# Attention with fused routing: a tile's scatters issued one, two and one inside the next head

## What was changed

In a head, `pool_head` issued the four scatters of tile n-2 after its last addition. Now the head issues those of tile n-3 instead: one after `weights`, two after `norm_root`, one after `route`. The wait for the slot numbers of tile n-3 moves to before `weights` and stands once. The first head that scatters is head 3. Behind the last full head (head 10) tile 8 is scattered at once, in the place where it was before. The loop over heads runs three times instead of four, with the remaining heads written out.

```diff
-            def scatter(r, par, ks=range(TOPK)):
-
-                held_wait(pool, slots_ready, r + 1)
+            def scatter(r, par, ks=range(TOPK), held=False):
+
+                if not held:
+                    held_wait(pool, slots_ready, r + 1)
                 for k in ks:
...
-            def pool_head(n, par, old=True, prep2=True):
+            def pool_head(n, par, old=True, prep2=True, rows=True):
 
                 pool.wait_ge(oacc_ready, n)
                 head_v(n + 1, 1 - par)
+                if rows:
+                    held_wait(pool, slots_ready, n - 2)
                 if old:
                     weights(n - 2)
+                if rows:
+                    scatter(n - 3, 1 - par, (0,), held=True)
                 if prep2:
                     norm_root(n + 2)
+                if rows:
+                    scatter(n - 3, 1 - par, (1, 2), held=True)
                 route(n - 1)
+                if rows:
+                    scatter(n - 3, 1 - par, (3,), held=True)
                 root_var(n - 1)
                 root_ms(n - 1)
                 base_add(n - 1)
-                if old:
-                    scatter(n - 2, par)
...
-            pool_head(1, 1, old=False)
+            pool_head(1, 1, old=False, rows=False)
+            pool_head(2, 0, rows=False)
             before = step.n
-            with pool.Fori(0, 4) as i:
+            with pool.Fori(0, 3) as i:
                 for p in (0, 1):
                     step.rebase(i * (2 * POOL_STEPS) + (before + POOL_STEPS * p))
-                    pool_head(i * 2 + (2 + p), p)
+                    pool_head(i * 2 + (3 + p), 1 - p)
                     assert step.n == POOL_STEPS, step.n
-            step.rebase(before + 8 * POOL_STEPS)
+            step.rebase(before + 6 * POOL_STEPS)
+            pool_head(NT - 3, 1)
             pool_head(NT - 2, 0, prep2=False)
+            scatter(NT - 4, 0)
```

## The computation

```python
h = jnp.concatenate([h, txt], axis=1)                      # 1536 tokens x 192
h = h + attn(layernorm(h))     # each of 12 heads is made from one 128-token tile: row blocks of q, v
h = h + ffn(layernorm(h))
# in ffn:
t = rmsnorm(x, norm_scale)
g = t @ gate_w.T + gate_b
top_vals, top_idx = jax.lax.top_k(g, 4)
route_w = softmax(top_vals)
out = sum over the 4 experts of route_w * expert(t)
```

## Where the time went without the edit

| what | value |
|---|---|
| time, median of 3 runs (lowest to highest) | 722.36 us (719.88 to 722.68) |
| the profiled execution's own time | 719.95 us |
| its span, first to last instruction | 718.2 us |
| busy in the span: PE, DVE, ACT, POOL | 629.7, 409.8, 384.9, 351.9 us |
| mean granted TensorE clock, share of full speed | 0.949 |
| stretch 252 to 480 us (the heads): span, PE, ACT, DVE, POOL busy | 228.0, 199.9, 183.6, 124.7, 116.6 us |
| scatters (L606): count, busy, mean | 48, 49.6 us, 1034 ns |

### One profiled run, no edit

One profiled execution on the slowest core, in us unless ns is written; L12 is line 12 of the kernel. 1 busy time (PEld: TensorE's weight loads), 2 busy tenths in 40 slices (PEclk: granted clock), 3 DMA queues, 4 the chain that ended last, 5 costly groups with the idle time before them and its releaser, 6 DMA issues.

```text
span 718.2 us, 17242 instructions
## 1 busy us (share of the span) xinstructions
PE 629.7 (88%) x4927; PEld 429.5 (60%) x4928; DVE 409.8 (57%) x1420; ACT 384.9 (54%) x733; POOL 351.9 (49%) x401
## 2 busy tenths in 40 slices
PE   5888899888986999899999999579999999999970
PEld 5776686677752222222222223359999999999960
DVE  0446757675654146655555554635676776767660
ACT  0323337534434999988999999113434434444330
POOL 3122323231433115555555546615687778877771
PEclk9999999999996899999999999769999999999995
DMA  8999999600017326545555231179989888899835
GB/s 319 417 335 304 343 317 337 222 1 1 12 55 143 86 92 195 153 141 155 141 154 155 68 69 55 47 233 285 246 232 256 233 239 253 235 244 241 231 59 81
DMA packets 78192, 132.61 MB, mean 185 GB/s; under 512 B 36859, under 2 KB 62892, under 8 KB 76876
## 3 DMA queue, kind: packets, MB, share of 16 engines
q1 hardware_dynamic: 64892, 116.79, 53.0%
q0 software_dynamic: 11712, 14.19, 10.2%
q10 hardware_dynamic: 1552, 1.18, 0.5%
HBM read 105.53 MB, written 58.42 MB: 228 GB/s over the span
## 4 chain that ended last, share of the span: by engine, by line
PE 64%; ACT 9%; DVE 8%; issue 5%; DMA 5%; POOL 4%; another core or an unknown queue 1%; SPq 1%; POOLq 0%; DVEq 0%; ACTq 0%
PE ps L1060 11%; PE ps L910 11%; PE ps L897 9%; PE ps L1089 7%; PE ps L1070 6%; ACT big L1191 3%; ACT mid L1191 3%; DMA odd_sum<-mid 3%; PE ps L744 2%; PE ps L753 2%; PE ps L829 2%; PE ps L839 1%; POOL rstd L516 1%; PE ps L857 1%; PE ps L774 1%
## 5 line engine op out<-in xcount | busy, mean ns | idle before, releaser
L1191 ACT ACTIVATE mid<-ps 128x1536 f32<-128x1536 f32 x108 | 152.6, 1457 | 21.8 <-PE ps L897 21.1
L897 PE MATMUL ps<-mid 52*128 52x512 f16 x432 | 89.2, 400 | 21.6 <-ACT big L1191 7.5
L1060 PE MATMUL ps<-mid,big 128*128 128x128 f32 x756 | 99.4, 282 | 0.7 <-ACT mid L1217 0.7
L1630 DVE TENSOR_SCALAR mid<-ps,big 128x128 f32<-128x128 f32 x189 | 54.6, 344 | 71.4 <-PE ps L1070 47.8
L1060 PEld LDWEIGHTS ps<-mid,big 128*128 128x128 f32 x756 | 91.8, 194 | 5.3 <-ACT mid L1217 1.4
L667 POOL TENSOR_TENSOR mid<-mid 128x384 f32<-128x384 f32 x61 | 65.8, 1079 | 54.1 <-ACT mid L1224 17.7
L910 PE MATMUL ps<-mid 128*32 128x384 f32 x864 | 87.6, 509 | 0.0
L1224 ACT ACTIVATE mid<-mid 128x384 f32<-128x384 f32 x63 | 32.9, 522 | 82.9 <-DVE mid L1630 44.8
L1089 PE MATMUL ps<-big,mid 128*128 x378 | 68.8, 330 | 2.3 <-DVE mid L1652 1.6
L897 PEld LDWEIGHTS ps<-mid 52*128 52x128 f16 x432 | 17.0, 95 | 86.7 <-ACT mid L1191 49.2
L1089 PEld LDWEIGHTS ps<-big,mid 128*128 128x128 f32 x378 | 60.4, 190 | 5.0 <-issue 4.9
(11 more groups left out here) (234 smaller groups left out, 1106.1 us busy)
## 6 DMA issues: line engine op xcount, KB each, us to landing
big<-w_cat SPq DMA_DIRECT2D x63, 576.0 KB
expert_in<-expert_in SPq DMA_DIRECT2D x16, 1774.5 KB, 48.3
big<-expert_in SPq DMA_DIRECT2D x63, 136.5 KB
w_cat<-w_a SPq DMA_DIRECT2D x4, 1536.0 KB, 7.4
big<-w SPq DMA_DIRECT2D x2, 2304.0 KB, 8.9
big<-patches SPq DMA_DIRECT2D x8, 512.0 KB, 8.7
big<-patches SPq DMA_DIRECT2D x2, 2048.0 KB, 21.5
w_cat<-w_b SPq DMA_DIRECT2D x2, 1536.0 KB, 7.5
```

The lines of the kernel that those rows point to most:

```text
L897: last = nc.tensor.matmul(SETS[kb % 2][:, c * 512:(c + 1) * 512], keysT[n_par][row:row + STK, kb * P:(kb + 1) * P], qrysT[n_par][row:row + ...
L1060: last = nc.tensor.matmul(banks[half][:, c * P:(c + 1) * P], w1_t[q][:, half * FF + c * P:half * FF + (c + 1) * P], xtT[r][:, 0:P], start= ...
L1191: nc.scalar.activation(probs[kb % 4], SETS[kb % 2], ACT.Exp, scale=0.5).then_inc(probs_ready, 1)
L1630: last = nc.vector.tensor_scalar(glu[r][:, c * P:(c + 1) * P], bank(1 + r)[:, c * P:(c + 1) * P], b1_cols[:, bass.ds(ex * 6 + c, 1)], 7.0, ...
```

## On the chip

New time over old: 1.0064, so slower.

| kernel | median us (lowest to highest) | ratio to the kernel before, 95% interval |
|---|---|---|
| before, same series | 724.1 (717.5 to 732.0), 26 runs | |
| the change | 728.1 (723.4 to 737.6), 26 runs | 1.0064 [1.0041, 1.0087] |

The change costs 0.64% by the ratio, some 4.6 us, and 4.0 us by the medians. So the difference of the two traces (10.5 us) is over twice the measured one, and the traces are read for what happens in a head, not for their totals.

A forecast was written before the change was run, and what follows sets the result against it. The prediction took a once-per-head chain through three engines, with almost no slack, to set the loss: 1.7 us late less 0.31 slack is 1.4, taken as 1.1 for each of eight heads, 9 us in all; 731 us, range 724 to 740.

The forecast's parts named there:

- TensorE would wait for the late copy ahead of the logits: In TensorE's fixed order the logits behind the copy precede further scores; the copy comes 1.7 us late, 1.4 after slack.
- taking the scatters from the end of the head frees nothing: At the head's end nobody waited for the four scatters; GpSimd still sat 1.65 us idle for VectorE before the weights.
- the addition comes 1.3 us late: Before the addition, three scatters of about 4.0 us meet 2.34 us idle and perhaps 0.4 before the root: 1.3 late.
- the fourth scatter adds 0.4 us: After the addition, the fourth scatter stands in a gap of 0.89 us and adds 0.4 us.
- the chain has almost no slack: Once-per-head chain through three engines: the copy waited only 0.31 us, so 1.4 of 1.7 us lateness remains per such head.
- the row buffer's wait for the landing: At the row buffer, waiting for the fourth scatter, issued only some 4 us ahead, may add a little; priced at nothing.
- the tail is unchanged: Behind the heads, the tail was said to keep its order; no time was put down for it.
- The way to the other side: ScalarE's stock of scores hides the late copy and gaps before the addition grow: about 722 us; within 0.5%, chance 0.16.

The follow-up runs named there:

- the three kernels that scatter at the end of the head: The kernel before (723.6 and 723.0 us); the same with idle powers in the four places (726.0 us); the same with TensorE filled by four zero products per head (720.7 us).
- the other five: The change (728.1 us); the change with all four scatters (722.4), the fourth (721.0) or first three (718.0) ahead of the powers; the change with TensorE filled (726.9).

## Looking back

### Why the prediction was right

The main cause: the scatters' time on GpSimd, put between the powers of the routing weights and the roots of the norms, lies on a chain of three engines (VectorE, TensorE, GpSimd) that every head runs through once, and lengthens it by about 0.47 us in each of eight heads. That is 3.8 us as an estimate, of the 4.6 us measured (ratio 1.0064 [1.0041, 1.0087]). Plain powers in the same four places, with the scatters left at the end of the head, brought 1.0103 [1.0053, 1.0153] (six runs, median 2.4 us above the kernel before); the four scatters moved ahead of the powers, otherwise as in the change, brought 1.0028 [0.9990, 1.0065] and took TensorE's waits for VectorE's copy of the transposed rows, with which the chain begins, from 7.9 to 0.4 us.

Point by point:

- The time, forecast at 731 us and measured at 728.1: inside the range, but partly by luck. The forecast rise was 9 us and the measured one 4.6, and the kernel before itself took 724.1 us in this series, not the 722.4 us from which the forecast started.
- That TensorE would wait for the late copy ahead of the logits: right. The waits appeared, 7.9 us in the heads, where none of its matmuls was listed as waiting for it before.
- That taking the scatters from the end of the head frees nothing: right for GpSimd, whose idle time ahead of the powers grew from 1.65 to 4.02 us in the head shown, but not for VectorE. Its copy of 128x600 values there took 0.56 us (median) in the three kernels that scatter at the end of the head, and 0.32 us in the other five. This shortens the chain by 0.2 us per head.
- That the addition comes 1.3 us late and the fourth scatter adds 0.4 us: about right. From the powers to the addition the head took 6.11 us before and 7.19 us after (+1.08), from there to the root of the variance 1.48 and 1.79 us (+0.31), 1.4 us together against 1.7 forecast.
- That the chain has almost no slack, so that all but 0.31 us of this reaches the head: wrong, and this is the term that was mis-sized, 1.1 us per head where 0.47 us was found. Slack stood in a second place: between the copy and the powers the head took 2.93 us before (323.18 to 326.11) and 1.99 us after (320.85 to 322.84). Before, VectorE waited 1.57 us for the logits, after, 0.71 us, since TensorE now stands ready for the copy and has nothing ahead of it. So 0.94 of the 1.4 us came back there in this head. Over all of the heads 4 to 9 without half clock (four before, three after) the links changed on average by -0.78 us from the copy to the powers, +1.42 us from there to the root, and -0.21 us from the root to the next copy, +0.43 us together. The 0.31 us that the forecast took off as slack was not used up: it stands ahead of the next copy in the trace after as well.
- That the row buffer's wait for the landing adds nothing much: right. In the trace after, the row buffer is written after GpSimd's root with 1.14 us of idle time put down to that root, as before, and with the last scatter alone left late the kernel took 718.0 us, ratio 0.9966.
- That the tail is unchanged: right. From the last head's copy of its sums to the first copy of the experts it took 25.45 us before (450.04 to 475.49) and 25.27 us after (457.26 to 482.53). The three variants with scatters moved ahead of the powers have the same tail and showed no loss.
- The way to the other side, in which ScalarE's stock of scores and longer gaps hide the delay altogether, did not come in full, but half of the forecast 9 us did vanish, mostly in the wait for the logits.

Three things stay open. First, how the 0.64% splits among the four scatters. With only the fourth taken out of the chain the loss was gone (0.9999 [0.9969, 1.0029]) although TensorE still waited 7.4 us for the copy; with only the fourth left in, it was gone too. The copy spacings (18.75 and 18.18 us against 18.62 before and 19.09 in the change) say that neither alone lengthens the chain much past what the head took anyway. But the spacing does not fix the time by itself: the change with TensorE filled ahead of the logits had 18.82 us and lost 0.79%, while 18.75 us went with no loss.

Second, the half clock. Taken with their half-clock stretches, the spacings of heads 4 to 10 in the two traces are 18.86 and 19.98 us on average, which would be the forecast 1.1 us, and such stretches make single runs of the change longer. But with TensorE filled ahead of the logits, which raised the granted clock over the heads from 0.91 to 0.99 in the traces, the ratio stayed at 1.0079 [1.0042, 1.0116]: they do not explain the difference of the medians.

Third, the experts behind the heads. Their code is the same in all kernels, yet from their first copy to the end the traces show 242.7 to 244.9 us in the three kernels that scatter at the end of the head and 245.1 to 247.7 us in the other five. The variants without a loss have it too, so it is not what sets the change apart from them, but no run isolates it, and part of the 4.6 us may lie there.

### What to carry to other kernels

Idle time of an engine is only free if it lies outside every chain that comes round once per iteration; here the same 5 us of scatters cost nothing measurable ahead of the powers, where GpSimd waited, and 0.64% behind them. When such a chain is lengthened, add up the idle time of all its links before pricing the delay, as engines upstream that now stand ready answer sooner. And test a suspected cause with work that does nothing else (plain powers in the place of the scatters) before blaming transfers or the clock.

### What the runs showed of the hardware

- The granted clock fell to 1.2 GHz after TensorE had stood idle for only 1.78 us, and stayed there for about 10 us although TensorE was busy for all of it. In another head of the same trace a wait of 1.83 us was followed by only 3 to 4 us at half clock. Four zero products per head in that place, with waits of up to 1.1 us left, removed most of these stretches.
- An indirect scatter of 128 rows held GpSimd for 0.96 to 1.20 us plus 0.15 to 0.31 us ahead of it, and when it stood between other work its neighbours moved by 1.2 to 1.4 us, much the same as a power of 128x5 values (1.16 us).
- VectorE's copy of 128x600 values (16 bit) took 0.56 us in the kernels whose scatters ran on GpSimd at that time and 0.32 us in those where they did not (medians of 12 copies in each trace).
- A higher granted clock over the heads (0.99 against 0.91 in the traces) brought the change little or nothing: 726.9 us filled against 728.1 us unfilled, ratios 1.0079 and 1.0064. So a clock stretch in one trace is a weak witness for a difference of 0.5%.
